# Moving part of a constant's addition from adding DMAs into the last layer of a graph network kernel

## The chip, the cores and the metric

The kernel runs on one core of a Trainium2 chip. The metric is the device time of one execution in microseconds, lower is better.

## The reference

Four layers of a graph network are applied to 100000 nodes of 128 float32 values, over 25000 edges that are sorted by destination. Each adds its result to x. Cut to what matters, the last one is:

```python
coef = jax.lax.rsqrt(deg[src] * deg[dst]) * edge_weights
msgs = x[src] * coef[:, None]
agg = jax.ops.segment_sum(msgs, dst, num_segments=n_nodes)
h = jax.nn.relu(agg @ W1 + b1)
return h @ W2 + b2
```

For a node without an incoming edge agg is 0, so layer 3 adds the same row, relu(b1) @ W2 + b2, to each of them. That row is the constant of this document. Only nodes at which an edge ends ("ends") need the whole computation.

## The kernel before, in words

The nodes are handled in 196 blocks of 128 partitions x 4 nodes (512 values, 256 KB; the last block has 40 partitions), the edges in 49 chunks of 512. The tensor `state3` in HBM holds x before layer 3, first for all nodes, behind them a row for each end.

Stages, with their place in the profile: the dense stage of layers 1 and 2 (`dense2_*`, with layer 1a's edges beside it, to about 1804 us), layer 1b (to 1871), layer 1c (to 2000), layer 2 over the edges (to 2455), layer 3 (to the end).

- **Dense stage.** VectorE makes a block's new x (`new_x`), SP stores it twice: `store_x3` to `state3` (L797) and `store_out` to the output (L803). Each store counts on one of four semaphores `dense_out`.
- **Constant.** The output then lacks the constant. GpSimd (POOL) adds it by DMAs that read, add and write the output: 49 of them, each over 4 blocks (1 MB). `add_early` (L824) issues 16 behind the dense stage, reading the pair of constant rows in `feat_cd`. `add_constant` (L833) issues 33 in layer 2, one behind the gathers of each chunk from 16 on, reading `wide`, a tile of the constant in `rows_ab`.
- **Layer 3.** POOL gathers a chunk's source rows from `state3` by four indirect DMAs (L1224) into one of four slots, freed by ScalarE's ReLU. VectorE takes statistics (L245), weighs the rows (L1418), TensorE turns them, VectorE sums along the edges by a scan over a mask (L574), TensorE and ScalarE apply W1, relu and W2, VectorE adds x (L1430) into `rows_o`. POOL scatters the result into the output by four indirect DMAs (L1397), eight chunks behind the gathers. SP loads masks (L554, four slots) and x rows (L1148).

Each engine works through its own list. `run_steps(count, stages)` writes the lists out: in step n it calls each stage (lag, f) with chunk n - lag, in the order in which the stages stand. Every engine waits on semaphores inside a stage, and nothing behind a waiting instruction on its engine goes ahead of it. The lists of layer 3 are:

```python
run_steps(CHUNKS, [(0, gather_of(...)), (8, scatter)])
run_steps(CHUNKS, [(0, mask_load(...)), (0, row_load(...))])
run_steps(CHUNKS, [(0, stats), (1, inverse), (3, sums), (0, variance), (1, shift), (2, weigh), (5, add)])
```

for POOL, SP and VectorE.

Of the kernel before, what the change touches and what calls it, by code (L numbers as in the profile page):

```python
# [36 lines left out]
def build_gnn(nc, x, src, dst, edge_weight, wself_t, wneigh_t, bias0, e1_src_t, e1_dst_t, e1_b, e1_g, e1_be,  # L37
              e2_t, e2_b, e2_g, e2_be, m1, m2, c1, c1_b, c2, c2_b, out):
    N = x.shape[0]
# [34 lines left out]
    with ExitStack() as ctx:  # L74
        def sb(name, shape, dt=F32):
            return ctx.enter_context(nc.sbuf_tensor(name, shape, dt))
# [224 lines left out]
        (l0_mm, d2_norm) = in_turn("l0_mm_and_later", CHUNKS, BLOCKS)  # L301
        (l0_ready,) = in_turn("l0_ready", CHUNKS)
        (l0_counts, d2_inv) = in_turn("l0_counts_and_later", CHUNKS, PAIRS)
        (scanned0, d2_x3, scanned1, scanned2, scanned3) = in_turn("scanned0_and_later", CHUNKS, BLOCKS, CHUNKS, CHUNKS, CHUNKS)
# [479 lines left out]
        def dense2_sync(sp, slow):  # L784
            def loads(t):
                for b in (2 * t, 2 * t + 1):
                    n = parts_of(b)
                    if b >= 12:
                        wait(sp, d2_x3, b - 11)
                    sp.dma_start(row_slots[b % 12][0:n].rearrange("p g d -> p (g d)"),  # L790
                                 state_blocks[b * P:b * P + n, :]).then_inc(dense_in[b % 12], 16)

            def store_x3(t):
                for b in (2 * t, 2 * t + 1):
                    n = parts_of(b)
                    wait(sp, d2_x3, b + 1)
                    sp.dma_start(state3_blocks[b * P:b * P + n, :], x3_slots[b % 4][0:n]).then_inc(dense_out[b % 4], 16)  # L797

            def store_out(t):
                for b in (2 * t, 2 * t + 1):  # L800
                    n = parts_of(b)
                    wait(sp, d2_x3, b + 1)
                    sp.dma_start(out_blocks[b * P:b * P + n, :], x3_slots[b % 4][0:n]).then_inc(dense_out[b % 4], 16)  # L803

            run_steps(PAIRS, [(0, loads), (5, store_x3), (5, store_out)] + slow, CHUNKS)
            for s in range(2):
                sp.wait_ge(l1_spilt[s], 16 * len(range(s, CHUNKS, 2)))
            for s in range(4):
                sp.wait_ge(dense_out[s], 48 * len(range(s, BLOCKS, 4)))
# [3 lines left out]
        WIDE_BLOCKS = -(-N // (4 * ROW))  # L813
        assert N % (4 * G) == 0 and WIDE_BLOCKS <= CHUNKS

        halves = feat_cd[:, 0:2].rearrange("p i f -> p (i f)").unsqueeze(1).to_broadcast([P, 2, 2 * ROW])

        def add_early(pool, c):

            if c == 0:  # L820
                pool.wait_ge(pair_made, 1)
                for s in range(4):
                    pool.wait_ge(dense_out[s], 48 * len(range(s, BLOCKS, 4)))
            pool.dma_start(out_wide[c * P:(c + 1) * P, :].rearrange("p (i f) -> p i f", i=2), halves,  # L824
                           accum_op=ALU.add).then_inc(constant_added, 16)

        def add_constant(pool, c):

            if c == EARLY_ADDS:
                pool.wait_ge(wide_made, 1)  # L830
            n = min(P, N // (4 * G) - c * P)
            if c < WIDE_BLOCKS:
                pool.dma_start(out_wide[c * P:c * P + n, :], wide[0:n, :], accum_op=ALU.add).then_inc(constant_added, 16)  # L833

        def d2_in(b):

# [2 lines left out]
        def dense2_vector(v, slow):  # L839
            nd = norm_d.begin("d2")  # L840

            def stats(t):
                for b in (2 * t, 2 * t + 1):
                    v.wait_ge(dense_in[b % 12], d2_in(b))
                    nd.moments(v, t, b % 2, row_slots[b % 12], parts_of(b))

            def centre(b):
                n = parts_of(b)
                nd.linked(v, b // 2, 2)
                if b >= 2:  # L850
                    wait(v, d2_turned, b - 1)
                mean2 = nd.small[0:n, (b // 2) % 4, 0, b % 2 * G:(b % 2 + 1) * G]
                v.scalar_tensor_tensor(na_h[0:n, b % 2], mean2.unsqueeze(2).to_broadcast([n, G, P]), -0.5,
                                       row_slots[b % 12][0:n, :, 0:P], ALU.mult, ALU.add).then_inc(d2_rows.sem, 1)

            def leak(b):
                n = parts_of(b)
                wait(v, d2_fifth, b + 1)
                v.tensor_tensor(leaky[b % 6][0:n], leaky[b % 6][0:n], banks[2 + b % 2][0:n, :], ALU.max).then_inc(d2_leaky.sem, 1)

            def clamp(t):
                wait(v, d2_root, t + 1)
                wait(v, nd.rooted, t + 1)
                v.scalar_tensor_tensor(len_small[:, t % 4, 1], nd.field(t, 3), 1e-12, len_small[:, t % 4, 1],
                                       ALU.mult, ALU.max).then_inc(d2_chain.sem, 1)

            def invert(t):
                wait(v, d2_chain, t + 1)
                v.reciprocal(len_small[:, t % 4, 1], len_small[:, t % 4, 1]).then_inc(d2_inv.sem, 1)

            def new_x(b):
                n, t = parts_of(b), b // 2
                wait(v, d2_inv, t + 1)
                if b >= 4:
                    v.wait_ge(dense_out[b % 4], 16 * len(range(b % 4, BLOCKS, 4)) + 32 * (b // 4))
# [353 lines left out]
        def layer2_pool(pool, nmax, rmax):  # L1229
# [11 lines left out]
                    pool.wait_ge(rows_found, 16 * TILES)  # L1241
                gather(c)

            assert (CHUNKS - FOUND - 1) * spread < FOUND
            run_steps(CHUNKS, [(0, found), (4, lambda c: add_constant(pool, c) if c >= EARLY_ADDS else None)])

        both_ends, h_n = feat_b4[:, 2:4], feat_cd

# [137 lines left out]

        l3_in, l3_rows, l3_out = Ring(gathered_a, 64, 2), Ring(rows_back, 16, 1), Ring(stored, 64, 1)

        def layer3_sync(sp):
            run_steps(CHUNKS, [(0, mask_load(sp, 1, scanned3, mask_in3)), (0, row_load(sp, lambda c: state3_ends[c].rearrange("p g d -> p (g d)"), l3_ready, l3_rows))])  # L1390

        def layer3_pool(pool, nmax, rmax):
            def scatter(c):
                s = c % 4
                wait(pool, l3_ready, c + 1)
                for g in range(G):
                    pool.indirect_dma_start(out=out, out_offset=index_of(end_t[:, 1, :], c, g),  # L1397
                                            in_=rows_o[:, s, g, 0:P], in_offset=None,
                                            bounds_check=nmax, oob_is_err=False).then_inc(l3_out[s], 16)

            pool.wait_ge(ends3_stored, 1)
            pool.wait_ge(constant_added, 16 * WIDE_BLOCKS)
            run_steps(CHUNKS, [(0, gather_of(pool, rmax, state3, P, l3_in, l3_rows_s)), (8, scatter)])
            l3_out.wait_all(pool)

        def layer3_vector(v):
# [17 lines left out]
            def add(c):  # L1424
                s = c % 4
                wait(v, l3_mm2, c + 1)
                l3_rows.wait(v, c)
                if c >= 4:
                    l3_out.wait(v, c - 4)
                v.tensor_tensor(rows_o[:, s, :, 0:P], rows4(banks[4 + c % 2][:, :]), rows4(x1_slots[s]), ALU.add).then_inc(l3_ready.sem, 1)  # L1430

            run_steps(CHUNKS, [(0, stats), (1, lambda c: ne.inverse(v, c)), (3, sums), (0, lambda c: ne.variance(v, c)),
                               (1, lambda c: ne.shift(v, c)), (2, weigh), (5, add)])

        def layer3_scalar(a):
            ne = norm_e.begin("l3")
# [499 lines left out]
```

## Time and profile before

| what | us |
|---|---|
| median of 3 runs | 2973.53 |
| lowest and highest of them | 2971.62, 2979.16 |
| the profiled execution's own time | 2981.33 |
| its span, first to last instruction | 2979.5 |
| VectorE busy | 2207.4 (74%) |
| POOL busy | 2171.9 (73%) |
| ScalarE busy | 1867.1 (63%) |
| TensorE matmul busy | 1848.7 (62%) |

The page describes one execution: busy time of each engine, the span in 40 slices, the chain of work that ended last, and groups of instructions with what ended the idle time before them. In rows, DVE is VectorE, ACT is ScalarE, PE is TensorE, SPq is an issue of a DMA by SP. "issue" is time in which an engine waited for nothing that the profile shows. A busy share is an average over stages with different limits, so stages are read apart, by windows.

### The profile page before, as it was taken

The numbers are of one execution on the slowest core, as the hardware profiler recorded it, in microseconds if no ns is written. First come the engines' busy times: TensorE is split into PE (matmuls) and PEld (weight loads), VectorE is DVE, ScalarE is ACT, GpSimd is POOL, SyncE is SP. The second block draws the span as 40 slices with busy tenths as digits, with TensorE's granted clock in tenths as the row PEclk, the third lists the DMA queues.
The fourth block names the chain that finished last, engine by engine and source line by source line (L and its number), as shares of the span: only waits on it lengthen the run. The fifth ranks groups of instructions, "written<-read, shape, count | busy, mean of one in ns | idle before, by whom it ended". The sixth has DMA issues, their size and how long they took to land. (4 is left out here: it accounts for less than half of the span.)

```text
span 2979.5 us, 41728 instructions
## 1 busy us (share of the span) xinstructions
PE 1848.7 (62%) x9549; PEld 1398.0 (47%) x9549; DVE 2207.4 (74%) x8785; ACT 1867.1 (63%) x5877; POOL 2171.9 (73%) x2020
## 2 busy tenths in 40 slices
PE   2768999876664666666666667345666654444453
PEld 1546766666664544544545442224555542222231
DVE  7998888876664999999999997676877764333332
ACT  1557999876663788887887887325766763222221
POOL 6775777788888777777777776756666637777776
PEclk9778999998987787887877878556878776555556
DMA  3768999766665788878887769983499983222222
GB/s 122 242 218 276 299 301 304 212 99 91 89 90 74 223 234 229 243 219 245 229 238 230 233 219 196 250 279 81 114 211 221 222 200 101 82 87 84 85 84 61
DMA packets 382387, 544.97 MB, mean 183 GB/s; under 512 B 66603, under 2 KB 195425, under 8 KB 377940
## 3 DMA queue, kind: packets, MB, share of 16 engines
q1 hardware_dynamic: 288382, 388.81, 42.7%
q0 software_dynamic: 93760, 153.49, 25.1%
q8 instruction: 80, 1.31, 0.2%
q14 instruction: 165, 1.35, 0.2%
HBM read 259.57 MB, written 284.10 MB: 182 GB/s over the span
## 5 line engine op out<-in xcount | busy, mean ns | idle before, releaser
L1224 POOL DMA_INDIRECT rows_ab<-state,src_row_t x392 | 399.2, 1018 | 226.8 <-issue 111.0
L773 POOL DMA_INDIRECT state<-rows_ab,end_t x196 | 305.7, 1560 | 59.8 <-issue 55.8
L245 DVE BATCH_NORM_STATS2 ne_stat<-rows_ab 128x6 f32<-128x128 f32 x392 | 85.3, 280 | 347.2 <-DMA rows_ab<-state,src_row_t 347.2
L942 PEld LDWEIGHTS bank<-m1w,feat_a 128*128 128x128 f32 x1568 | 235.4, 225 | 156.0 <-ACT feat_a L897 99.1
L942 PE MATMUL bank<-m1w,feat_a 128*128 128x128 f32 x1568 | 252.4, 313 | 83.6 <-ACT feat_a L897 73.8
L691 POOL DMA_INDIRECT src_row_t<-row_of,src_t x196 | 220.5, 1125 | 85.1 <-issue 65.5
L268 ACT ACTIVATE ne_small<-ne_small,eps_col 128x4 f32<-128x4 f32 (+1 forms) x147 | 43.4, 296 | 354.2 <-DVE ne_small L263 354.2
L969 POOL DMA_INDIRECT rows_o<-state,src_t x196 | 199.0, 1016 | 82.5 <-issue 48.9
L284 ACT ACTIVATE na_h<-xin,nd_small 128x128 f32<-128x128 f32 x528 | 233.5, 615 | 37.4 <-DVE nd_small L277 37.4
L606 POOL DMA_INDIRECT hidden<-e_rows,idx_t x196 | 195.4, 997 | 79.8 <-issue 59.5
L682 POOL DMA_INDIRECT row_of<-end_rows,end_t x196 | 204.8, 1045 | 59.7 <-issue 59.4
L583 POOL DMA_INDIRECT hidden<-in_x,dst_e_t x196 | 195.4, 997 | 71.0 <-issue 58.8
L1397 POOL DMA_INDIRECT out_x<-rows_o,end_t x196 | 199.3, 1017 | 59.7 <-issue 59.1
L979 POOL DMA_INDIRECT rows_o<-state,dst_t x196 | 199.0, 1015 | 59.8 <-issue 59.8
L655 PE MATMUL bank<-rows_ab,xin 128*128 128x196 f32 x784 | 170.0, 379 | 108.3 <-ACT xin L641 108.3
L1072 PE MATMUL bank<-feat_ends,e1s 128*128 128x512 f32 x98 | 99.3, 1116 | 216.0 <-issue 203.5
L655 PEld LDWEIGHTS bank<-rows_ab,xin 128*128 128x128 f32 x784 | 154.2, 221 | 119.7 <-ACT xin L641 119.7
L1379 PE MATMUL bank<-m1w,feat_a 128*128 128x128 f32 x392 | 108.6, 371 | 143.4 <-DVE feat_b L1274 143.4
L1459 PE MATMUL bank<-ident,na_h 128*128 128x128 f32 x196 | 52.2, 418 | 228.3 <-DVE na_h L1418 228.3
L245 DVE BATCH_NORM_STATS2 nd_stat<-xin 128x6 f32<-128x128 f32 x784 | 160.3, 277 | 1.6 <-DMA xin<-state 1.6
L284 ACT ACTIVATE na_h<-rows_ab,ne_small 128x128 f32<-128x128 f32 x392 | 160.8, 488 | 0.1
L1379 PEld LDWEIGHTS bank<-m1w,feat_a 128*128 128x128 f32 x392 | 83.9, 265 | 155.2 <-DVE feat_b L1274 155.2
(246 smaller groups left out, 6644.1 us busy)
## 6 DMA issues: line engine op xcount, KB each, us to landing
state<-rows_o SPq DMA_DIRECT2D x244, 260.0 KB, 3.9
state<-xin SPq DMA_DIRECT2D x195, 256.0 KB
out_x<-xin SPq DMA_DIRECT2D x195, 256.0 KB
rows_ab<-state SPq DMA_DIRECT2D x131, 260.0 KB, 4.5
xin<-in_x SPq DMA_DIRECT2D x131, 256.0 KB, 4.7
out_x<-rows_ab POOLq DMA_DIRECT2D x32, 1024.0 KB
mask<-mask_line SPq DMA_DIRECT2D x196, 128.0 KB, 4.0
xin<-state SPq DMA_DIRECT2D x98, 256.0 KB, 2.7
```

Source lines behind the costliest of these rows:

```text
L245: last = v.bn_stats(self.stat[0:parts, t % 4, at * G + g, :], rows[0:parts, g, 0:P])
L284: last = nc.scalar.activation(out[0:parts, g, :], rows[0:parts, g, 0:P], ACT.Relu, bias=self.small[0:parts, t % 4, 6, col:col + 1], scale= ...
L583: pool.indirect_dma_start(out=e_slots[s][:, g * P:(g + 1) * P], out_offset=None, in_=x, in_offset=index_of(dst_e_t[:, :], c, g)).then_inc( ...
L655: last = nc.tensor.matmul(pick_bank(c, g), hot[c % 2][k][:, g * P:(g + 1) * P], edge_table[:, k, :], start=(k == 0), stop=(k == 1))
L682: pool.indirect_dma_start(out=row_of, out_offset=index_of(end_t[:, 1, :], c, g), in_=end_rows[:, c * G + g:c * G + g + 1], in_offset=None, ...
L691: pool.indirect_dma_start(out=src_row_t[:, c * G + g:c * G + g + 1], out_offset=None, in_=row_of, in_offset=index_of(src_t[:, :], c, g), b ...
L773: pool.indirect_dma_start(out=state, out_offset=index_of(end_t[:, 0, :], c, g), in_=messages[c % 4][:, g, :], in_offset=None, compute_op=A ...
L942: last = nc.tensor.matmul(banks[2 + b % 2][0:n, g * P:(g + 1) * P], feat_a[:, b % 2, g * P:g * P + n], W["m1w"][:, :], start=True, stop=True)
L969: pool.indirect_dma_start(out=ends_s[:, s, g, :], out_offset=None, in_=state[0:N, :], in_offset=index_of(src_t[:, :], c, g), bounds_check= ...
L979: pool.indirect_dma_start(out=ends_d[:, s, g, :], out_offset=None, in_=state[0:N, :], in_offset=index_of(dst_t[:, :], c, g), bounds_check= ...
L1224: pool.indirect_dma_start(out=rows_ab[:, s, g, 0:width], out_offset=None, in_=source, in_offset=index_of(src_row_t[:, :], c, g), bounds_ch ...
L1397: pool.indirect_dma_start(out=out, out_offset=index_of(end_t[:, 1, :], c, g), in_=rows_o[:, s, g, 0:P], in_offset=None, bounds_check=nmax, ...
```

## The change

The last 80 blocks of the output (from `GROUND` = 116 on) are no longer stored by the dense stage nor covered by adding DMAs. 29 adding DMAs remain: 13 early, 16 in layer 2, one in every third chunk. In layer 3 SP loads these 80 blocks from `state3` in pairs, VectorE adds the constant (`ground`), and SP stores them to the output. Results of layer 3 are kept in `hidden`, and POOL's scatters all follow behind its last gather, after waits for the adds and for the 80 blocks' stores.

```diff
-        EARLY_MAPS, EARLY_ADDS = 8, 16
+        EARLY_MAPS, EARLY_ADDS = 8, 13
...
+        ADDS = 29
+        GROUND = 4 * ADDS
...
             def store_out(t):
                 for b in (2 * t, 2 * t + 1):
+                    if b >= GROUND:
+                        continue
...
-            run_steps(CHUNKS, [(0, found), (4, lambda c: add_constant(pool, c) if c >= EARLY_ADDS else None)])
+            def later_adds(c):
+                if c % 3 == 0 and EARLY_ADDS + c // 3 < ADDS:
+                    add_constant(pool, EARLY_ADDS + c // 3)
...
+            run_steps(CHUNKS, [(0, found), (4, later_adds)])
...
+        ground_slots = x1_slots[4:8] + [feat_cd[:, i] for i in range(4)]
...
+        def ground_pair(c):
+
+            return [j for j in (2 * c, 2 * c + 1) if GROUND + j < BLOCKS]
...
         def layer3_sync(sp):
-            run_steps(CHUNKS, [(0, mask_load(sp, 1, scanned3, mask_in3)), (0, row_load(sp, lambda c: state3_ends[c].rearrange("p g d -> p (g d)"), l3_ready, l3_rows))])
+            def ground_load(c):
+                for j in ground_pair(c):
+                    b, n = GROUND + j, parts_of(GROUND + j)
+                    if j >= 8:
+                        sp.wait_ge(dense_out[j % 4], ground_stored(j - 8))
+                    sp.dma_start(ground_slots[j % 8][0:n], state3_blocks[b * P:b * P + n, :]).then_inc(dense_in[4 + j % 8], 16)
+
+            def ground_store(c):
+                for j in ground_pair(c):
+                    b, n = GROUND + j, parts_of(GROUND + j)
+                    wait(sp, l3_ground, j + 1)
+                    sp.dma_start(out_blocks[b * P:b * P + n, :], ground_slots[j % 8][0:n]).then_inc(dense_out[j % 4], 16)
+
+            run_steps(CHUNKS, [(0, ground_load), (2, ground_store), (0, mask_load(sp, 1, scanned3, mask_in3)), (0, row_load(sp, lambda c: state3_ends[c].rearrange("p g d -> p (g d)"), l3_ready, l3_rows))])
...
             pool.wait_ge(ends3_stored, 1)
-            pool.wait_ge(constant_added, 16 * WIDE_BLOCKS)
-            run_steps(CHUNKS, [(0, gather_of(pool, rmax, state3, P, l3_in, l3_rows_s)), (8, scatter)])
+            run_steps(CHUNKS, [(0, gather_of(pool, rmax, state3, P, l3_in, l3_rows_s))])
+            pool.wait_ge(constant_added, 16 * ADDS)
+            for s in range(4):
+                pool.wait_ge(dense_out[s], ground_stored(BLOCKS - GROUND - 4 + s))
+            run_steps(CHUNKS, [(0, scatter)])
...
-                if c >= 4:
-                    l3_out.wait(v, c - 4)
-                v.tensor_tensor(rows_o[:, s, :, 0:P], rows4(banks[4 + c % 2][:, :]), rows4(x1_slots[s]), ALU.add).then_inc(l3_ready.sem, 1)
+                v.tensor_tensor(slice_of(hidden, c, ROW), banks[4 + c % 2][:, :], x1_slots[s], ALU.add).then_inc(l3_ready.sem, 1)
+
+            def ground(c):
+                for j in ground_pair(c):
+                    n = parts_of(GROUND + j)
+                    v.wait_ge(dense_in[4 + j % 8], ground_in(j))
+                    v.tensor_tensor(ground_slots[j % 8][0:n], ground_slots[j % 8][0:n], wide[0:n, 0:ROW], ALU.add).then_inc(l3_ground.sem, 1)
...
-                               (1, lambda c: ne.shift(v, c)), (2, weigh), (5, add)])
+                               (1, lambda c: ne.shift(v, c)), (2, weigh), (5, add), (4, ground)])
```

How the lists change at three places follows. SP at the start of layer 3, before (L1211 is the end of layer 2; xin at L1148 is the x rows):

```order
L1211 DMA state<-rows_o 512x1x128 x8
L554 DMA mask<-mask_line 128x512
L1148 DMA xin<-state 128x512
L554 DMA mask<-mask_line 128x512
L1148 DMA xin<-state 128x512
L554 DMA mask<-mask_line 128x512
L1148 DMA xin<-state 128x512
```

and of the changed kernel (L1422 are the loads and L1428 the stores of the pairs of blocks, L1155 the x rows; the semaphore `l0_mm_and_later` counts VectorE's sums, `d1_ready_and_later` its results of layer 3):

```order
L1422 DMA xin<-state 128x512 [waits dense_out0]
L1422 DMA xin<-state 128x512 [waits dense_out1]
L1428 DMA out_x<-feat_cd 128x512 [waits l0_mm_and_later] x2
L554 DMA mask<-mask_line 128x512 [waits scanned0_and_later]
L1155 DMA xin<-state 128x512 [waits d1_ready_and_later]
L1422 DMA xin<-state 128x512 [waits dense_out2]
L1422 DMA xin<-state 128x512 [waits dense_out3]
L1428 DMA out_x<-feat_cd 128x512 [waits l0_mm_and_later] x2
L554 DMA mask<-mask_line 128x512 [waits scanned0_and_later]
```

A mask's load stands behind two loads and two stores of its step. VectorE in one step of layer 3, changed kernel (L1461 is the weighting, L1471 the sum with x, L1477 the sums with the constant):

```order
L245 BN_STATS ne_stat<-rows_ab 128x6 [waits gathered2]
L245 BN_STATS ne_stat<-rows_ab 128x6 x3
L252 TENSOR_TENSOR ne_small<-ne_stat 128x2x4 [waits ne_chain]
L254 TENSOR_TENSOR ne_small<-ne_stat 128x4
L259 SCALAR_TENSOR_TENSOR ne_small<-ne_small 128x4 [waits ne_chain]
L273 RECIPROCAL ne_small<-ne_small 128x4 [waits ne_rooted]
L574 SCALAR_TENSOR_TENSOR feat_a<-mask,feat_a,bank 128x512 [waits d1_copied_and_later,scanned0_and_later,mask_landed3,edge_turned]
L263 SCALAR_TENSOR_TENSOR ne_small<-ne_small 128x4 [waits ne_chain]
L277 SCALAR_TENSOR_TENSOR ne_small<-ne_small 128x4 [waits ne_inverted]
L1461 TENSOR_TENSOR na_h<-na_h,coef_t 128x512 [waits edge_rows]
L1471 TENSOR_TENSOR hidden<-bank,xin 128x512 [waits rows_back1,d1_mm_and_later]
L1477 TENSOR_TENSOR feat_cd<-feat_cd,rows_ab 128x512 [waits dense_in8]
```

Two rows like the last one end each step from 4 to 43. POOL at the change from layer 2 to layer 3, before:

```order
L1224 DMA rows_ab<-state,src_row_t 128x130 x4
L833 DMA out_x<-rows_ab 128x2048 x4
L833 DMA out_x<-rows_ab 106x2048
L1224 DMA rows_ab<-state,src_row_t 128x128 x36
L1397 DMA out_x<-rows_o,end_t 100000x128 x4
L1224 DMA rows_ab<-state,src_row_t 128x128 x4
L1397 DMA out_x<-rows_o,end_t 100000x128 x4
```

and of the changed kernel:

```order
L1231 DMA rows_ab<-state,src_row_t 128x130 x12
L840 DMA out_x<-rows_ab 128x2048
L1231 DMA rows_ab<-state,src_row_t 128x130 x8
L840 DMA out_x<-rows_ab 128x2048
L1231 DMA rows_ab<-state,src_row_t 128x128 x196
L1437 DMA out_x<-hidden,end_t 100000x128 x196
```

All gathers of the layer stand ahead of all its scatters.

## Rows read from the trace of the kernel before

**Rows 1.** Page, parts 2 (40 slices, tenths) and 4 (chain that ended last).
```profile
DMA  3768999766665788878887769983499983222222
...
POOL rows_ab L1224 9%; POOL out_x L1397 7%; DMA mask<-mask_line 3%; DMA xin<-state 2%; POOL src_row_t L691 1%; DMA rows_ab<-state,src_row_t 1%; PE bank L1127 1%; PE bank L1379 1%; DVE ne_stat L245 1%; PE bank L1380 1%; PE bank L1381 1%; ACT square L1345 1%; ACT feat_cd L1337 0%; ACT na_h L284 0%; DVE rows_o L1303 0%
```

**Rows 2.** Groups of POOL in layer 3: count, busy us and mean ns, idle before and its releaser.
```profile
L1397 POOL DMA_INDIRECT out_x<-rows_o,end_t x196 | 199.3, 1017 | 59.7 <-issue 59.1 <-DMA out_x<-rows_o,end_t 0.6
L1224 POOL DMA_INDIRECT rows_ab<-state,src_row_t x196 | 198.6, 1013 | 99.2 <-issue 59.5 <-SPq L1215 39.7
```

**Rows 3.** Timeline of POOL, layer 3: start us, us, instruction, idle before it.
```profile
2455.73 1.13 POOL L1224 DMA_INDIRECT rows_ab<-state,src_row_t  x1 [39.69 <-SPq L1215]
...
2496.73 1.00 POOL L1224 DMA_INDIRECT rows_ab<-state,src_row_t  x1 [0.31 <-issue]
...
2970.66 0.98 POOL L1397 DMA_INDIRECT out_x<-rows_o,end_t  x1 [0.31 <-issue]
2971.95 0.98 POOL L1397 DMA_INDIRECT out_x<-rows_o,end_t  x1 [0.30 <-issue]
```

**Rows 4.** Timeline of all engines, one VectorE step without scatters beside it.
```profile
2499.32 0.87 DVE L245 BATCH_NORM_STATS2 ne_stat<-rows_ab 128x6 f32<-128x128 f32 x4 [1.20 <-DMA rows_ab<-state,src_row_t]
...
2500.69 1.28 DVE L574 TENSOR_TENSOR_SCAN feat_a<-mask,feat_a,bank 128x512 f32<-128x512 bf16 x1
...
2502.05 0.68 DVE L1418 TENSOR_TENSOR na_h<-na_h,coef_t 128x512 f32<-128x512 f32 x1
...
2502.65 0.68 DVE L1430 TENSOR_TENSOR rows_o<-bank,xin 128x512 f32<-128x512 f32 x1
...
2503.36 0.32 SPq L1148 DMA_DIRECT2D xin<-state  x1
...
2504.52 0.87 DVE L245 BATCH_NORM_STATS2 ne_stat<-rows_ab 128x6 f32<-128x128 f32 x4 [1.19 <-DMA rows_ab<-state,src_row_t]
```

**Rows 5.** Timeline of POOL, the early adds.
```profile
1803.54 17.71 POOL L824 DMA_DIRECT2D out_x<-feat_cd  x16 [15.99 <-DMA out_x<-xin]
```

**Rows 6.** Busy time by engine in layer 1b (last three: granted clock, DMA share, GB/s).
```profile
1810.00:1870.00 60.00, 50.00 (x98) 16.20 (x98) 54.95 (x87) 51.83 (x76) 48.41 (x49) 0.93 1.06 210
```

**Rows 7.** Chain of waits in layer 1c: start us, us, what.
```profile
1873.50 17.03 DMA mask<-mask_line
...
1891.96 0.60 DVE rows_o L1182
...
1892.94 8.35 DMA mask<-mask_line
...
1903.69 3.92 DMA mask<-mask_line
...
1913.85 5.83 DMA mask<-mask_line
```

**Rows 8.** Busy time by engine in layer 2, without and with adds.
```profile
2100.00:2170.00 70.00, 44.99 (x288) 40.90 (x288) 58.60 (x229) 53.90 (x207) 45.74 (x46) 0.83 0.47 115
...
2300.00:2400.00 100.00, 65.11 (x380) 61.04 (x380) 77.45 (x301) 67.87 (x258) 61.53 (x61) 0.77 0.99 225
```

**Rows 9.** The same, end of the dense stage.
```profile
1420.00:1780.00 360.00, 233.97 (x1274) 175.98 (x1273) 344.13 (x1435) 295.90 (x1184) 270.48 (x262) 0.80 0.76 230
```

**Rows 10.** The mask tile in layer 1c.
```profile
DMA to landing us min/median/max: 3.9/4.2/7.8
```

**Rows 11.** Timeline of SP's issues, layer 2 (9 chunks, then 27).
```profile
2096.56 0.52 SPq L1207 DMA_DIRECT2D xin<-state  x1
...
2168.69 0.52 SPq L1207 DMA_DIRECT2D xin<-state  x1
...
2407.11 0.52 SPq L1207 DMA_DIRECT2D xin<-state  x1
```

**Rows 12.** The mask tile in layer 3.
```profile
DMA to landing us min/median/max: 3.0/3.2/4.2
```

**Rows 13.** The tile row_before, 0.5 KB loads.
```profile
DMA to landing us min/median/max: 1.9/2.0/2.1
```

More of the change, by code:

```diff
@@ L300, in build_gnn @@
         (l1_turned_d, l2_turned_d) = in_turn("edge_turned_d", CHUNKS, CHUNKS)
-        (l0_mm, d2_norm) = in_turn("l0_mm_and_later", CHUNKS, BLOCKS)
+        (l0_mm, d2_norm, l3_ground) = in_turn("l0_mm_and_later", CHUNKS, BLOCKS, BLOCKS)
         (l0_ready,) = in_turn("l0_ready", CHUNKS)
@@ L776, in scatter0_pool, with stored_of @@
             l0_out.wait_all(pool)
+        ADDS = 29
+        GROUND = 4 * ADDS
+        def stored_of(b):
+            at = b // 4
+            return 16 * (len(range(b % 4, BLOCKS, 4)) + at + min(at, ADDS))
         len_small = sb("len_small", [P, 4, 2, 2 * G])
@@ L808, in dense2_sync @@
             for s in range(4):
-                sp.wait_ge(dense_out[s], 48 * len(range(s, BLOCKS, 4)))
+                sp.wait_ge(dense_out[s], stored_of(BLOCKS + s))
         wide = rows_ab[:, 4:8].rearrange("p i g d -> p (i g d)")[:, 0:4 * ROW]
         out_wide = out.rearrange("(a g) d -> a (g d)", g=4 * G)
-        WIDE_BLOCKS = -(-N // (4 * ROW))
-        assert N % (4 * G) == 0 and WIDE_BLOCKS <= CHUNKS
+        assert N % (4 * G) == 0 and BLOCKS % 4 == 0
         halves = feat_cd[:, 0:2].rearrange("p i f -> p (i f)").unsqueeze(1).to_broadcast([P, 2, 2 * ROW])
@@ L822, in add_early @@
                 for s in range(4):
-                    pool.wait_ge(dense_out[s], 48 * len(range(s, BLOCKS, 4)))
+                    pool.wait_ge(dense_out[s], stored_of(BLOCKS + s))
             pool.dma_start(out_wide[c * P:(c + 1) * P, :].rearrange("p (i f) -> p i f", i=2), halves,
@@ L830, in add_constant @@
                 pool.wait_ge(wide_made, 1)
-            n = min(P, N // (4 * G) - c * P)
-            if c < WIDE_BLOCKS:
-                pool.dma_start(out_wide[c * P:c * P + n, :], wide[0:n, :], accum_op=ALU.add).then_inc(constant_added, 16)
+            pool.dma_start(out_wide[c * P:(c + 1) * P, :], wide[:, :], accum_op=ALU.add).then_inc(constant_added, 16)
         def d2_in(b):
@@ L874, in new_x @@
                 if b >= 4:
-                    v.wait_ge(dense_out[b % 4], 16 * len(range(b % 4, BLOCKS, 4)) + 32 * (b // 4))
+                    v.wait_ge(dense_out[b % 4], stored_of(b))
                 for g in range(G):
@@ L1242, in found @@
                 gather(c)
-            assert (CHUNKS - FOUND - 1) * spread < FOUND
-            run_steps(CHUNKS, [(0, found), (4, lambda c: add_constant(pool, c) if c >= EARLY_ADDS else None)])
+            def later_adds(c):
+                if c % 3 == 0 and EARLY_ADDS + c // 3 < ADDS:
+                    add_constant(pool, EARLY_ADDS + c // 3)
+            assert (CHUNKS - FOUND - 1) * spread < FOUND and 3 * (ADDS - EARLY_ADDS) <= CHUNKS
+            run_steps(CHUNKS, [(0, found), (4, later_adds)])
         both_ends, h_n = feat_b4[:, 2:4], feat_cd
@@ L1387, in build_gnn, with ground_in, ground_stored @@
         l3_in, l3_rows, l3_out = Ring(gathered_a, 64, 2), Ring(rows_back, 16, 1), Ring(stored, 64, 1)
-        def layer3_sync(sp):
-            run_steps(CHUNKS, [(0, mask_load(sp, 1, scanned3, mask_in3)), (0, row_load(sp, lambda c: state3_ends[c].rearrange("p g d -> p (g d)"), l3_ready, l3_rows))])
+        ground_slots = x1_slots[4:8] + [feat_cd[:, i] for i in range(4)]
+        def ground_in(j):
+            slot = 4 + j % 8
+            earlier = 32 * len(range(slot, BLOCKS, 12)) + (16 * len(range(slot, CHUNKS, 8)) if slot < 8 else 0)
+            return earlier + 16 * (j // 8) + 16
+        def ground_stored(j):
+            return stored_of(BLOCKS + j % 4) + 16 * (j // 4) + 16
+        def ground_pair(c):
+            return [j for j in (2 * c, 2 * c + 1) if GROUND + j < BLOCKS]
+        def layer3_sync(sp):
+            def ground_load(c):
[10 more added lines that the diff above has]
+            run_steps(CHUNKS, [(0, ground_load), (2, ground_store), (0, mask_load(sp, 1, scanned3, mask_in3)), (0, row_load(sp, lambda c: state3_ends[c].rearrange("p g d -> p (g d)"), l3_ready, l3_rows))])
         def layer3_pool(pool, nmax, rmax):
@@ L1397, in scatter @@
                     pool.indirect_dma_start(out=out, out_offset=index_of(end_t[:, 1, :], c, g),
-                                            in_=rows_o[:, s, g, 0:P], in_offset=None,
+                                            in_=slice_of(hidden, c * G + g, P), in_offset=None,
                                             bounds_check=nmax, oob_is_err=False).then_inc(l3_out[s], 16)
             pool.wait_ge(ends3_stored, 1)
-            pool.wait_ge(constant_added, 16 * WIDE_BLOCKS)
-            run_steps(CHUNKS, [(0, gather_of(pool, rmax, state3, P, l3_in, l3_rows_s)), (8, scatter)])
+            run_steps(CHUNKS, [(0, gather_of(pool, rmax, state3, P, l3_in, l3_rows_s))])
[3 more added lines that the diff above has]
+            run_steps(CHUNKS, [(0, scatter)])
             l3_out.wait_all(pool)
```

## The prediction

> **What bounds the kernel now.** I read the page first: its chain of waits ends with a long run of POOL, gathers at L1224 and scatters at L1397, and its row of DMA shares falls to 2 and 3 tenths over the last sixth of the span [rows 1]. So the end of the program isn't short of DMA, it is short of POOL. The groups of instructions of the last stage (layer 3, from 2455.7 us) say the same: 196 gathers and 196 scatters of about 1.01 us, each with 0.30 us of "issue" before it, fill the stage, and POOL waits for almost nothing else once the stage has begun [rows 2]. It runs from 2455.73 to the last scatter at 2971.95, which takes 0.98 us, and the span ends 6.6 us after that at 2979.5: 523.8 us in all [rows 3].
>
> Then I looked at how fast the other engines can follow when gathers stand alone. They do so for the first nine chunks of layer 3, since scatters lag by eight. One step of VectorE there lasts 5.20 us from one chunk's statistics to the next (2499.32 to 2504.52), of which 1.19 us is waiting for the gather [rows 4]. The work between is 1.37 us ahead of the scan (2499.32 to 2500.69) and 2.64 us from the scan's start to the end of the sum (2500.69 to 2502.65 plus 0.68). VectorE keeps up, with 1.19 us to spare.
>
> Ahead of layer 3 two stages are short of DMA. The adds issued at 1803.54 [rows 5] keep the 16 DMA engines full (share 1.06) through layer 1b [rows 6], and the first masks of layer 1c take 17.03 and 8.35 us to be there where a later one takes 3.92 [rows 7]. In layer 2 the DMA share is 0.47 without adds and 0.99 with one in each chunk [rows 8]. In the dense stage of layers 1 and 2 VectorE is busy for 344 of 360 us [rows 9], so what is taken from its stores is worth nothing there.
>
> **The change, part by part.**
>
> *Dense stage.* 80 stores of 256 KB go from SP's queue. VectorE sets that stage [rows 9] and hides them: 0. POOL's wait for the last stores before the first add was 15.99 us and was ended by such a store [rows 5]; the state3 stores issued about 1 us earlier on the same queue remain, so 1 us.
>
> *Early adds, 16 to 13.* One price for 1 MB: the adds start at 1803.54; the mask issued at 1892.94 still took 8.35 us and the one at 1903.69 took 3.92, so I put the end of the adds at about 1893: 5.6 us each [rows 5, 7]. Three are 17 us. The two slow masks lost 17.03 + 8.35 - 2 x 4.2 = 17 us [rows 7, 10]. I take 15 of it, bounds 8 and 17, as the new backlog would still reach some us into the stage, which starts at 1871.
>
> *Layer 2, 33 adds to 16.* The load of one chunk was issued at 2096.56, of the ninth after it at 2168.69: 8.01 us a chunk without adds. From there 27 chunks to 2407.11: 8.83 us with an add in each [rows 11]. So an add costs 0.82 us where the DMA engines are full. If it cost the same now, 17 adds fewer would give 14 us; if with one add in three chunks the engines no longer fill and it costs nothing, 33 x 0.82 = 27. Working out the share (0.47 plus 5.6 us in 24) gives 0.70, so some cost and not all: 18.
>
> *Layer 3, VectorE.* 80 sums of 128x512, two in each step from 4 to 43. Nearest row: the weighting of the same size, 0.68 us [rows 4]. With 1.36 us more, a step has 1.37 + 2.64 + 1.36 = 5.37 us of work against 5.20 of gathers. By itself that is 40 x 0.17 = 7 us, and the cover of 1.19 us is gone.
>
> *Layer 3, SP.* This is the term that decides. SP's program now puts in step c: loads of pair c, stores of pair c - 2, mask c, rows c. The stores wait for VectorE's sums of pair c - 2, which VectorE makes as the last thing in its step c + 2 (it lags by 4). The next step, c + 3, opens with statistics and then wants mask c for its scan. Before, mask c was issued three steps ahead of its scan; now it can't be issued before the very end of the step ahead of it. A ring of four masks is worth nothing, as SP stands in front of it. So one step becomes a closed round:
> - from the end of VectorE's last sum to mask's issue: 0.38 us, as in layer 1c, where a store stands between in the same way (1891.96 + 0.60 to 1892.94) [rows 7];
> - the mask's landing: 4.2 us, the median of layer 1c, where each mask is issued right behind a 256 KB store [rows 10]; ends 3.2, layer 3's own masks with nothing ahead [rows 12], and 5.83, a slow one in layer 1c [rows 7];
> - 0.06 us until the scan starts; 2.64 us to the end of the sum; 1.36 us for two sums more [rows 4].
>
> Together 8.64 us a step, with the ends 7.6 and 10.3. The statistics (1.37 us) lie beside the landing. Loads for pairs are issued a step and more ahead, gathers run up to four chunks ahead: neither is in the round.
>
> The Trainium skill, "DMA: Bandwidth & Descriptors", section "Anatomy of one DMA — SWDGE (gpsimd) path", fits a DMA's time as some 2.0 us plus its bytes at 436 GB/s, so about 2.3 us for this mask; by it the round would be some 6.7 us. That fit is for DMAs of the other kind of queue, and no row of a 128 KB mask here is below 3.0 us [rows 12], so the sum stays with the rows.
>
> *Layer 3, POOL.* Scatters no longer stand between gathers; they follow all of them. Time from the stage's start: step 7 began at 43.6 us [rows 3, 4], so step 4 at 28.0, and the first pair's sums end at 28.0 + 1.37 + 2.0 + 1.36 = 32.7. The last pair's end 39 rounds later. Then one more mask behind a store (4.6), its scan to sum (2.6), and in step 45 the statistics, scan and shift (2.7) and the ReLU that frees the last slot (2.0): 12; the last chunk's gathers (4 x 1.30): 5.2. Then 196 scatters at 1.29 [rows 3], 252.8, and the 6.6 us tail. Layer 3 = 32.7 + 39p + 17.2 + 252.8 + 6.6 = 309.3 + 39p. With p = 8.64: 646.3, against 523.8: **122 us slower**. Before, the other engines' work lay beside POOL's 253 us of scatters; now POOL idles 3.4 us a step among the gathers and does the scatters afterwards with nothing beside them.
>
> *Sum:* 122 - 1 - 15 - 18 = +88 us. The profiled execution took 2981.33 us (span 2979.5), 7.8 us over the median of the runs, 2973.53. I take the difference onto the median: 2973.5 + 88 = 3061, rounded 3060.
>
> **The rivals.**
> - *A, masks are in time* (faster): the scan never waits for a mask, and layer 3's gathers run at VectorE's 5.37 us. For it: the masks were always early before [rows 4]. Against: SP's order. It decides below p = (523.8 + 34 - 309.3) / 39 = 6.4 us. At 5.37 layer 3 takes 518.7, 5 less than before: 2973.5 - 5 - 34 = 2934.
> - *B, a quick mask*: the round is there, but the mask lands in 2.0 us, like the smallest DMA whose landing the trace shows [rows 13]. p = 6.4, +1 from no change: 2975. The skill's fit named above tends this way. Against: 3.0 us is the least for a mask.
> - *C, the mask queues behind two stores*, 512 KB, besides gathers: landing 5.8, p = 10.3, layer 3 711: +187 - 34 = 3127.
> - *D, the gains ahead don't come*: the masks and loads of layers 1c and 2 find another wait (1, 8 and 14 us instead): 2973.5 + 122 - 23 = 3073, inside the range.
>
> **How the numbers follow.** The forecast with its ends 7.6 and 9.5 has 0.79, C 0.10, A 0.06, B 0.05. About 0.3% (9 us) is what a measurement can tell from no change. Low end: p = 7.6 with the full gains (1, 17, 27): 605.7 - 523.8 - 45 = +37, 3010. High end: C's 3127. B's band straddles no change. Faster 0.07, same 0.04, slower 0.89.
>
> **What would show it.** In the changed profile: VectorE's scan in layer 3 idle some 3 us a step, released by the mask, in steps 5 to 44; mask landings of about 4.2 us; gathers spaced 8.6 us a chunk with POOL waiting for ReLU; then 196 scatters without a wait; layer 3 some 645 us long. In layer 2, a chunk near 8.2 us and a DMA share near 0.7; in layer 1c, no mask of 17 us. If instead the scan's wait is short and gathers run every 5.4 us, A is right and my reading of SP's order wrong. If the stages ahead aren't some 34 us shorter, the price of an add was wrong.

## The result and the profile after

| | before | after |
|---|---|---|
| median of 4 runs each, us | 2976.35 | 3101.49 |
| lowest and highest | 2971.62, 2982.01 | 3096.48, 3105.49 |
| span of the profiled execution | 2979.5 | 3094.7 |

The change makes the kernel slower by 4.2% (ratio 1.042, 95% interval 1.0403 to 1.0436), by 125 us on the medians. The prediction had 3060 us, 88 slower, in a range of 3010 to 3127. Of the two profiled executions, the one before lay 5 us above its median (2981.33) and the one after 5 us below (3096.48), so the spans below differ by 115 us and not by 125.

The page of the changed kernel, its part 1 head, the rows of POOL and DMA in 40 slices, and the chain of waits by engine:

```profile
span 3094.7 us, 41870 instructions
...
POOL 6775777788887777777777768576764544446776
...
DMA  4769999665655888888655588756766455654111
...
DMA 10%; POOL 9%; DVE 7%; issue 6%; PE 5%; ACT 3%; SPq 1%; DVEq 0%; ACTq 0%; POOLq 0%
```

The rows of POOL and of the chain in the kernel before:

```profile
POOL 6775777788888777777777776756666637777776
...
POOL 17%; issue 7%; DMA 6%; PE 4%; DVE 3%; ACT 2%; SPq 0%; DVEq 0%; ACTq 0%; POOLq 0%
```

The chain's largest share is now DMA, and POOL's row falls to 4 tenths in layer 3, where it had stood at 7, then rises to 7 again with a DMA share of 1 tenth beside it. The end of the program is in two parts: slow gathers, then scatters with nothing beside them.

The marks of the stages are in POOL's timeline: the first early add, the first instruction of layer 2, the first gather of layer 3:

```profile
1800.51 14.41 POOL L833 DMA_DIRECT2D out_x<-feat_cd  x13 [14.54 <-DMA state<-xin]
...
1990.32 1.00 POOL L691 DMA_INDIRECT src_row_t<-row_of,src_t  x1 [21.71 <-SPq L1167]
...
2419.55 1.07 POOL L1231 DMA_INDIRECT rows_ab<-state,src_row_t  x1 [42.97 <-SPq L1222]
```

| stretch, us | before | after | difference | predicted |
|---|---|---|---|---|
| to the first early add | 1803.5 | 1800.5 | -3.0 | -1 |
| to the start of layer 2 (layers 1b and 1c) | 198.3 | 189.8 | -8.5 | -15 |
| layer 2 | 453.9 | 429.2 | -24.7 | -18 |
| layer 3 | 523.8 | 675.2 | +151.4 | +122 |
| span | 2979.5 | 3094.7 | +115.2 | +88 |

Before, layer 2 started at 2001.82 and layer 3 at 2455.73 [rows 3].

So the stages ahead gave the 36 us that the sum had at 34, and layer 3 took 29 us more than the sum had. These are differences of two single profiles. In the other runs, stages with the same code differ by up to 5 us ahead of the first early add (1798.03 to 1802.53), by 2 us in layers 1b and 1c (189.1 to 191.3, and 198.3 to 200.6 with the code before) and by 7 to 9 us in layer 2 (428.1 to 436.9, and 447.2 to 453.9). Layer 3 is far beyond that. Where in layer 3? The groups of POOL's instructions there, with the idle time ahead of them:

```profile
L1231 POOL DMA_INDIRECT rows_ab<-state,src_row_t x196 | 204.4, 1043 | 251.9 <-ACT na_h L284 161.2 <-issue 47.7 <-SPq L1222 43.0
L1437 POOL DMA_INDIRECT out_x<-hidden,end_t x196 | 192.9, 984 | 59.8 <-issue 58.5 <-DVE hidden L1471 0.6 <-DMA out_x<-hidden,end_t 0.6
```

The scatters run without a wait, 1.29 us each. The gathers, which before had no wait but their issue [rows 2], wait 161 us for ScalarE's ReLU (na_h). What ScalarE waits for in turn is in the chain of waits; two rounds of it (start, duration, what):

```profile
2602.88 0.34 SPq L1428
...
2603.26 5.03 DMA mask<-mask_line
...
2608.37 0.16 DVE feat_a L574
...
2609.78 0.60 DVE na_h L1461
2610.38 0.60 DVE hidden L1471
2610.98 1.21 DVE xin L1477 x2
...
2612.21 0.34 SPq L1428
...
2612.59 5.12 DMA mask<-mask_line
...
2617.79 0.16 DVE feat_a L574
```

The round is the one of the prediction: the store's issue (2602.88), 0.38 us on the mask's issue with a landing of 5.03 us, the scan (2608.37), then weighting, sum with x, two sums with the constant, and again the store. From scan to scan 9.42 us. The mask tile, the idle time of VectorE that it ended (us, times), and its landing:

```profile
  DMA mask<-mask_line: 160.3, 39
...
DMA to landing us min/median/max: 3.0/5.0/5.8
```

39 waits of 4.1 us, one in each step, and a landing of 5.0 us where layer 1c had 4.2 [rows 10] and layer 3 before had 3.2 [rows 12]. TensorE has no piece in this round, and its granted clock in the stage (0.55 from 2600 to 2700 us) is the one of the kernel before (0.55 there too), so it isn't the clock.

### The profile page after: what moved, and what is told of

Its sections match the earlier page's. It is cut to its first block and busy times, and to the rows that moved or that the text cites. A ratio compares the mean times of both kernels' runs of the same rounds, so it can differ in the third digit from the quotient of the medians.

```text
span 3094.7 us, 41870 instructions
## 1 busy us (share of the span) xinstructions
PE 1833.2 (59%) x9549; PEld 1384.2 (45%) x9549; DVE 2251.9 (73%) x8865; ACT 1865.9 (60%) x5877; POOL 2151.7 (70%) x2000
## 3 DMA queue, kind: packets, MB, share of 16 engines
q14 instruction: 166, 1.36, 0.2%
## 5 line engine op out<-in xcount | busy, mean ns | idle before, releaser
L949 PEld LDWEIGHTS bank<-m1w,feat_a 128*128 128x128 f32 x1568 | 235.6, 225 | 155.5 <-ACT feat_a L904 100.6
L949 PE MATMUL bank<-m1w,feat_a 128*128 128x128 f32 x1568 | 252.5, 313 | 83.1 <-ACT feat_a L904 73.7
L574 DVE TENSOR_TENSOR_SCAN feat_a<-mask,feat_a,bank 128x512 f32<-128x512 bf16 x96 | 122.8, 1280 | 183.8 <-DMA mask<-mask_line 160.3
L682 POOL DMA_INDIRECT row_of<-end_rows,end_t x196 | 200.6, 1024 | 59.7 <-issue 59.7
L1437 POOL DMA_INDIRECT out_x<-hidden,end_t x196 | 192.9, 984 | 59.8 <-issue 58.5
L1390 PE MATMUL bank<-m1w,feat_a 128*128 128x128 f32 x392 | 101.9, 351 | 140.0 <-DVE feat_b L1285 140.0
L284 ACT ACTIVATE nb_h<-rows_o,ne_small 128x128 f32<-128x128 f32 x392 | 156.6, 505 | 0.0
```

Source lines behind the costliest of these rows:

```text
L284: last = nc.scalar.activation(out[0:parts, g, :], rows[0:parts, g, 0:P], ACT.Relu, bias=self.small[0:parts, t % 4, 6, col:col + 1], scale= ...
L682: pool.indirect_dma_start(out=row_of, out_offset=index_of(end_t[:, 1, :], c, g), in_=end_rows[:, c * G + g:c * G + g + 1], in_offset=None, ...
L949: last = nc.tensor.matmul(banks[2 + b % 2][0:n, g * P:(g + 1) * P], feat_a[:, b % 2, g * P:g * P + n], W["m1w"][:, :], start=True, stop=True)
```

## The experiments

All ratios are to the kernel before, measured beside it on the same chip. "Round" is the time of one step in layer 3, worked out as in the prediction from the stage's length: (length - 309.3) / 39. The mean from scan to scan over 34 steps in the middle of the stage is a little less: 9.25 us in the changed kernel, 5.50 in e1, 7.10 in e4, 8.28 in e5 and 5.85 in e6.

**e1, masks first.** Only the order of SP's stages in layer 3:

```diff
-            run_steps(CHUNKS, [(0, ground_load), (2, ground_store), (0, mask_load(...)), (0, row_load(...))])
+            run_steps(CHUNKS, [(0, mask_load(...)), (0, row_load(...)), (0, ground_load), (2, ground_store)])
```

> The changed kernel, with SP's list of layer 3 in another order: mask and x rows first in each step, then the loads and the stores of the pairs. Mask c + 1 is then issued behind the stores that wait for VectorE's step c + 2, and needed in step c + 4: a whole step of lead. Theory (the wait of SP for VectorE's last sums, standing ahead of the mask, closes a round of 9.4 us): the scan no longer waits for a mask, a step falls to VectorE's own 5.4 us, layer 3 from 675 to about 520 us, the whole to about 2945 us, 1% faster than before the change. Rival (the pairs' DMA traffic or VectorE's sums set the step, whatever the order): layer 3 stays above 600 us and the whole above 3030.

Measured: 2950.75 us, ratio 0.9905 (0.9886 to 0.9924). The 150 us between this and the changed kernel hang on the order of four stages in one list. Timeline of VectorE and SP in two steps:

```profile
2599.14 1.28 DVE L574 TENSOR_TENSOR_SCAN feat_a<-mask,feat_a,bank 128x512 f32<-128x512 bf16 x1
...
2601.73 1.28 DVE L1477 TENSOR_TENSOR feat_cd<-feat_cd,rows_ab 128x512 f32<-128x512 f32 x2
...
2602.44 0.94 SPq L1428 DMA_DIRECT2D out_x<-feat_cd  x2
...
2603.42 0.49 SPq L554 DMA_DIRECT2D mask<-mask_line  x1
...
2605.43 1.28 DVE L574 TENSOR_TENSOR_SCAN feat_a<-mask,feat_a,bank 128x512 f32<-128x512 bf16 x1
...
2607.95 1.28 DVE L1477 TENSOR_TENSOR xin<-xin,rows_ab 128x512 f32<-128x512 f32 x2
...
2609.65 0.46 SPq L554 DMA_DIRECT2D mask<-mask_line  x1
...
2611.21 1.28 DVE L574 TENSOR_TENSOR_SCAN feat_a<-mask,feat_a,bank 128x512 f32<-128x512 bf16 x1
```

From scan to scan 6.29 and 5.78 us here; over 34 steps 5.50, and 5.65 by the formula from the stage's length, 530 us (2418.55 to 2948.1). The mask issued at 2603.42 is not for the scan 2 us later but for the next one. Its landing and the idle time that it ended:

```profile
  DMA mask<-mask_line: 2.0, 4
...
DMA to landing us min/median/max: 3.1/6.0/7.3
```

The landing has become longer than in the changed kernel (6.0 us against 5.0), and it costs 2.0 us in all in place of 160. The theory holds; its size of 5.4 us a step was a little low. POOL's gathers show why:

```profile
L1231 POOL DMA_INDIRECT rows_ab<-state,src_row_t x196 | 208.1, 1062 | 101.8 <-issue 59.2 <-SPq L1222 42.0 <-ACT na_h L284 0.6
```

They wait 0.6 us for ReLU, so POOL bounds the stage again, but one takes 1.06 us where the kernel before had 1.01 [rows 2]. Four of them with their issue make 4 x (1.062 + 0.302) = 5.46 us a chunk.

**e2, scatters last alone.** The kernel before, with the results kept in `hidden` and all scatters behind all gathers:

```diff
-            run_steps(CHUNKS, [(0, gather_of(pool, rmax, state3, P, l3_in, l3_rows_s)), (8, scatter)])
+            run_steps(CHUNKS, [(0, gather_of(pool, rmax, state3, P, l3_in, l3_rows_s))])
+            run_steps(CHUNKS, [(0, scatter)])
```

> The kernel before, with one part of the change alone: results of layer 3 kept in hidden, all scatters behind all gathers; constant, stores and adds as before. Theory (the reordering itself costs nothing, as POOL issues the same 392 DMAs without a wait): gathers every 5.2 us a chunk, then scatters at 1.29 us, layer 3 about 519 us against 523.8, the whole 2971 us, 0.2% less than before. Rival (the engines can't follow gathers at 5.2 us a chunk over 49 chunks, and POOL's idle time among gathers is lost, as nothing fills it): a step of 5.5 us or more, layer 3 over 533 us, the whole over 2985.

Measured: 2971.76 us, ratio 0.9978 (0.9965 to 0.9991), layer 3 519.7 us. POOL's groups in it:

```profile
L1224 POOL DMA_INDIRECT rows_ab<-state,src_row_t x200 | 202.4, 1012 | 103.0 <-issue 60.3 <-SPq L1215 40.5 <-ACT na_h L284 2.2
L1397 POOL DMA_INDIRECT out_x<-hidden,end_t x196 | 193.0, 985 | 59.8 <-issue 59.2 <-DMA out_x<-hidden,end_t 0.6
```

The window takes in the last four gathers of layer 2 (200 in place of 196), and the 2.2 us for ReLU are theirs. The idle time of layer 3's own 196 is their issue and the wait for the stage's start. Moving the scatters is free by itself: with them last, a slow gather phase is no longer hidden, but they are not a cost of their own.

**e3, no pairs.** The changed kernel with `ground_load`, `ground`, `ground_store` and POOL's wait for them taken out:

```diff
-            run_steps(CHUNKS, [(0, ground_load), (2, ground_store), (0, mask_load(...)), (0, row_load(...))])
+            run_steps(CHUNKS, [(0, mask_load(...)), (0, row_load(...))])
...
-                               (1, lambda c: ne.shift(v, c)), (2, weigh), (5, add), (4, ground)])
+                               (1, lambda c: ne.shift(v, c)), (2, weigh), (5, add)])
```

> The changed kernel without the pairs' loads, sums and stores in layer 3; the last 80 blocks of the output are left out (but for rows that scatters write). Theory: layer 3 about 518 us, the stages ahead 36 us shorter than before the change, the whole about 2943 us; what lies between this and the changed kernel, 157 us, is the price of the pairs as they are ordered there. Rival (part of the loss comes from scatters that stand last): layer 3 over 533 us here too.

Measured: 2945.96 us, ratio 0.9886 (0.9863 to 0.9909), layer 3 517.5 us (2424.30 to 2941.8). Its gathers:

```profile
L1231 POOL DMA_INDIRECT rows_ab<-state,src_row_t x196 | 195.9, 999 | 101.5 <-issue 59.4 <-SPq L1222 42.1
```

Two things follow. The pairs as ordered in the change cost 156 us. And ordered as in e1 they cost 5 us of the whole and 12 of layer 3 (529.5 against 517.5; layer 2 happened to be longer in e3's profile): 160 DMAs of 256 KB and 80 sums of VectorE nearly vanish beside the gathers. The 12 us are POOL's: its gathers are busy for 195.9 us here and 208.1 in e1. The size is rough: e7 and e8 below have e1's code in layer 3, and their profiles have 533.9 and 526.2 us for it, with gathers busy for 212.5 and 202.6. Whether VectorE's sums or the pairs' traffic lengthen the gathers no run here tells apart.

**e4 and e5, what stands ahead of the mask.** In both the round stays closed. e4 waits for both sums, issues the mask, then both stores; e5 puts one store ahead and one behind:

```diff
+            def ground_wait(c):
+                if ground_pair(c):
+                    wait(sp, l3_ground, max(ground_pair(c)) + 1)
...
-            run_steps(CHUNKS, [(0, ground_load), (2, ground_store), (0, mask_load(...)), (0, row_load(...))])
+            run_steps(CHUNKS, [(0, ground_load), (2, ground_wait), (0, mask_load(...)), (2, ground_store), (0, row_load(...))])
```

> The changed kernel, SP waits for both sums of the pair, issues the mask, and only then the pair's stores. The round stays closed, but no store is issued between the wait and the mask. If the landing of 5.0 us (4.2 in my sum) is that long because the mask stands behind two stores of 256 KB in the queue: landing 3.2 us, a step of 3.2 + 0.1 + 0.1 + 3.9 = 7.3 us, layer 3 about 595 us, the whole about 3020. If it is the load of the DMA engines in general: landing 5.0, a step of 9.0, layer 3 about 660, the whole about 3086.

> The changed kernel, SP's order in layer 3: first store of the pair, wait for the second sum, mask, second store. One store of 256 KB stands ahead of the mask, as in layer 1c, in place of two (changed kernel, landing 5.0, step 9.4 us) or none (e4, landing 3.0, step 7.1). Theory (what stands ahead in the queue sets the landing): landing about 4.1 us, a step of 0.1 + 4.1 + 0.1 + 3.9 = 8.2 us, the whole 3008 + 40 x 1.1 = 3052 us. Rival (only the wait for the second store's issue counts, and the landing is bound by something else): landing 3.0 or 5.0, the whole near 3010 or 3085.

e4 measured 3008.03 us, ratio 1.0093 (1.007 to 1.0117); e5 3065.55 us, ratio 1.0302 (1.0273 to 1.033). The mask tile in layer 3 of e4:

```profile
  DMA mask<-mask_line: 72.7, 38
...
DMA to landing us min/median/max: 2.9/3.0/3.6
```

and of e5:

```profile
  DMA mask<-mask_line: 120.0, 38
...
DMA to landing us min/median/max: 3.7/4.4/5.2
```

| kernel | stores ahead of the mask | landing, median | layer 3 | round | whole |
|---|---|---|---|---|---|
| e4 | 0 | 3.0 | 587.2 | 7.1 | 3008 |
| e5 | 1 | 4.4 | 637.0 | 8.4 | 3066 |
| changed | 2 | 5.0 | 675.2 | 9.4 | 3101 |

The same DMAs move in all three; only their order differs. e4 came out 12 us under what I expected and e5 14 us over, most of it by landings of 3.0 and 4.4 in place of 3.2 and 4.1 (some 8 and 12 us over 39 rounds). It isn't the load of the DMA engines in general: their share from 2600 to 2700 us is 0.75 in e4, 0.65 in e5 and 0.62 in the changed kernel, highest where the landing is shortest. The landing follows the number of stores in the queue ahead, and the rest of the round stays at 4.0 to 4.4 us. The Trainium skill, "DMA: Bandwidth & Descriptors", section "Queues, rings and completion order", says that each DMA engine takes the descriptors of a ring in their order; by that rule the mask waits behind the stores of its own queue, and the trace agrees with 3.0, 4.4 and 5.0 us. The estimate of 2.3 us that the prediction drew from the Trainium skill's fit, which is for the other kind of queue, isn't reached in any of them: 2.9 us is the least.

**e6, stores a step later.** `(2, ground_store)` becomes `(3, ground_store)` in SP's list, all else as in the change.

> The changed kernel with the pairs' stores at lag 3 in place of 2 in SP's list; all else, the two stores right ahead of each mask too, stays. Mask c then stands behind VectorE's step c + 1, not c + 2: one step of lead. Theory (lead, not the place of the stores in the queue, decides): no round, a step of 5.5 us as in e1, the whole within 5 us of e1's 2951. Rival (stores right ahead of a mask delay it by more than the lead): the step stays over 6 us, the whole above 2975.

Measured: 2964.43 us, ratio 0.9962 (0.9941 to 0.9982). Layer 3 takes 538.5 us, a round of 5.9. The round of 9.4 is gone, so lead is what mattered most: two stores still stand right ahead of each mask, whose median landing is 5.3 us. But it is 14 us over e1, not within 5, so my expectation was too good. SP's timeline:

```profile
2601.47 0.90 SPq L1428 DMA_DIRECT2D out_x<-xin  x2
...
2602.42 0.49 SPq L554 DMA_DIRECT2D mask<-mask_line  x1
...
2602.95 1.11 SPq L1155 DMA_DIRECT2D xin<-state  x1
...
2605.70 1.17 SPq L1422 DMA_DIRECT2D xin<-state  x2
...
2606.91 0.90 SPq L1428 DMA_DIRECT2D out_x<-feat_cd  x2
...
2607.86 0.48 SPq L554 DMA_DIRECT2D mask<-mask_line  x1
```

The loads at 2605.70 start 1.6 us after SP had issued what stands ahead of them, the x rows (2602.95 + 1.11). They wait for `dense_out`, the landing of the stores of the pair four steps back, which at lag 3 were issued only one step before, at 2601.47. So the loads stand waiting ahead of the next stores and the next mask, and VectorE waits 23.0 us for masks in this stage against 2.0 in e1. That this wait is the store's landing I read from SP's list and the timeline; it wasn't tried by itself.

**e7 and e8, the price of an adding DMA.** Both are e1 with another number of adds: e7 leaves out the 16 in layer 2, e8 has 5 early and 24 in layer 2, one in every second chunk.

```diff
-        EARLY_MAPS, EARLY_ADDS = 8, 13
+        EARLY_MAPS, EARLY_ADDS = 8, 5
...
-                if c % 3 == 0 and EARLY_ADDS + c // 3 < ADDS:
-                    add_constant(pool, EARLY_ADDS + c // 3)
+                if c % 2 == 0 and EARLY_ADDS + c // 2 < ADDS:
+                    add_constant(pool, EARLY_ADDS + c // 2)
```

> Kernel e1 (masks first) without the 16 adds in layer 2; 64 blocks of the output lack the constant, that part is left out. It prices the 16 adds that the change keeps. Theory from the changed trace (7.96 us a chunk with an add in every third, against 8.01 without adds before): they cost nothing, the whole within 4 us of e1's 2951. Rival (0.82 us each, as where one stood in every chunk): 13 us less, 2938.

> Kernel e1 with the 29 adds split otherwise: 5 early and 24 in layer 2, one in every second chunk. Theory: the DMA share of layer 2 rises from 0.68 to 0.47 + 5.6/16 = 0.82, still short of full, so the adds cost little (under 4 us), and layer 1c loses its last slow mask (7.95 us against 4.2) and some of the traffic after it: 3 to 8 us less ahead. Together 0 to 6 us under e1's 2951. Rival (an add costs 0.82 us from the first on): 8 more in layer 2 cost 7 us, no gain.

e7 measured 2948.72 us, ratio 0.9902 (0.9874 to 0.9931); e8 2949.72 us, ratio 0.9914 (0.9891 to 0.9937). Neither can be told from e1 by its ratio. e7 bears out that the 16 adds cost next to nothing: it is 2 us under e1, not 13. Layer 2 by windows (the last columns are clock, DMA share, GB/s), e7, then e8:

```profile
2100.00:2300.00 200.00, 128.88 (x820) 118.24 (x820) 169.07 (x653) 149.88 (x573) 123.12 (x123) 0.82 0.48 117
```

```profile
2100.00:2300.00 200.00, 128.06 (x779) 118.87 (x780) 166.95 (x642) 149.74 (x572) 139.21 (x136) 0.81 0.80 180
```

| kernel | adds in layer 2 | DMA share beside them | layer 2, us |
|---|---|---|---|
| e7 | none | 0.48 | 426.1 |
| e1 | 16, one in 3 chunks | 0.68 | 428.1 |
| changed | 16, one in 3 chunks | 0.69 | 429.2 |
| e8 | 24, one in 2 chunks | 0.80 | 432.2 |
| e2 | 33, one in each of the last 33 chunks | 0.99 | 447.2 |
| before | 33, one in each of the last 33 chunks | 0.99 | 453.9 |

The last two have the same code in this stage and differ by 7 us, and e3, with the code of e1 there, had 436.9, 9 more. So the 6 us between e7 and e8 can't be told from nothing. The 33 adds cost 21 to 28 us against e7, which is clear of that. Not only the number changes between the rows, but also how closely the adds stand: with one in each chunk the DMA engines are full (0.99), and each add costs the 0.82 us of [rows 11]; with one in two chunks they aren't (0.80), and 24 of them cost 6 us, no more than the spread. No run has 33 adds spread over all chunks. POOL's issue of e8's early adds:

```profile
1800.79 5.62 POOL L833 DMA_DIRECT2D out_x<-feat_cd  x5 [14.52 <-DMA state<-xin]
```

From there to layer 2's start at 1987.46 it is 186.7 us, against 189.8 with 13 and 198.3 with 16: leaving out three adds gave 8.5 us, leaving out another eight only 3.1. In e8 that gain and the 4 us more in layer 2 about cancel, so the small gain that its theory expected over e1 isn't shown.

## Why the prediction came out as it did

- **Which stage, which wait: right.** SP's list puts each mask behind stores that wait for VectorE's last sums of the step before; VectorE's next scan wants that mask. The chain of waits after shows this round, and e1 opens it by order alone: 150 us.
- **The mask's landing: mis-sized.** The term was 4.2 us, taken from layer 1c, where one store stands ahead. Here two stand ahead, and it is 5.0. The issue, scan and sums, 4.44 us in my sum, were 4.3 to 4.4. So the round was 9.3 to 9.4 in place of 8.64. Counted from scan to scan (9.26), 39 rounds make up 24 of the 29 us by which layer 3 was missed (646 against 675). I had counted the number of stores only for the rival C, at 5.8 us, which was too much by as much as 4.2 was too little. So the cause is C's, two stores ahead, at a smaller price than C had. That the round still fell under the forecast's end of 9.5 was luck of the number: that end was not drawn with two stores in mind. e5, with one store, measured 4.4 and a round of 8.4, where the row applied.
- **The formula 309.3 + 39p: 5 us short.** With p as the mean from scan to scan over the 40 steps up to 2819.24, 9.26 us, it gives 670 for 675.2. e2 comes out the same way: 5.27 us a step gives 515 for 519.7.
- **Scatters last at no cost of their own: right** (e2, 0.2% faster). VectorE's 80 sums were put at 7 us: e1 against e3 has 5 for the whole and 12 for layer 3. The size is near, but not by the step that the sum names: VectorE's 5.37 us was to outlast the gathers' 5.20, and in e1 the gathers themselves grew to 5.46 us a chunk.
- **Dense stage: 3.0 us for 1.** POOL's wait ahead of the adds fell from 15.99 us, ended by a store of the output, to 14.54, ended by a state3 store: 1.5 us, near the 1 of the sum. The other 1.5 us are within what single profiles differ by: e2, with the stage as it was before, begins its adds at 1801.21.
- **Early adds: -8.5 for -15.** The chain of waits in layer 1c, start, duration, what:

```profile
1869.38 7.95 DMA mask<-mask_line
...
1881.49 4.07 DMA mask<-mask_line
...
1896.40 5.44 DMA mask<-mask_line
...
1904.25 5.07 DMA mask<-mask_line
```

  The first mask's 17.03 us has become 7.95 and the second's 8.35 has become 4.07 [rows 7], 13.4 us less, and the stage shortens by 8.5. What VectorE waited for masks from 1871 to 2000 us (us, times), before and after:

```profile
  DMA mask<-mask_line: 33.4, 26
```

```profile
  DMA mask<-mask_line: 24.0, 24
```

  That is 9.4 us less, near the 8.5. The term was mis-sized: the sum took the time from a mask's issue to its landing as lost, but part of it lies beside work of VectorE. In the 17.03 us from the mask's issue at 1873.50 VectorE ran two scans of the layer, at 1878.87 and 1885.61. Later masks, at 5.44 and 5.07 us, are no slower than the slow one before (5.83 [rows 7]).
- **Layer 2: -24.7 for -18.** The loads that begin and end 38 steps of it:

```profile
2068.87 0.52 SPq L1214 DMA_DIRECT2D xin<-state  x1
...
2371.33 0.52 SPq L1214 DMA_DIRECT2D xin<-state  x1
```

  That is 7.96 us a step, as quick as the 8.01 without adds before [rows 11] and the 7.92 of the same 38 steps in e7, at a DMA share of 0.69. By windows, layer 2 and layer 3:

```profile
2200.00:2300.00 100.00, 64.80 (x410) 60.63 (x411) 82.47 (x321) 74.03 (x281) 66.81 (x64) 0.83 0.69 164
...
2600.00:2700.00 100.00, 55.63 (x163) 31.55 (x164) 55.05 (x165) 27.77 (x66) 45.15 (x44) 0.55 0.62 181
```

  Of the two bounds, 14 if an add keeps its price and 27 if it costs nothing, the second was nearer. The stages ahead gave 36 us for 34 only because two misses cancel: 6.5 us too little in layers 1b and 1c, 6.7 too much in layer 2. The second row shows that the DMA engines aren't full in the round either (0.62): it is a chain of waits one behind the other, not a lack of bandwidth.

Rival A (masks in time) is what e1 makes of the kernel, and its condition was right too: the order of SP's list. It had the price of the whole at 2934 and of layer 3 at 518.7; e1 measured 2951 and 529.5, as its gathers grew longer. It is the best complete version found, 0.95% faster than the kernel before; e8 can't be told from it. Rival B's mask of 2.0 us was never seen: the least landing of a mask in the runs is 2.9.

## What to carry to other kernels

A queue's issuing engine is an ordered list. Before a step that waits for a late result (a store) is put into it, look at what stands behind, and how far ahead of its use that is issued: a ring of four slots gives no lead if the loads that fill it stand behind a wait for the end of the step before. Put loads that free slots allow ahead of stores that wait. And price a DMA by whether the engines are full where it runs: 24 adds of 1 MB, one in every second chunk, cost about 6 us, hardly more than nothing, and 33 in the last 33 chunks, where they filled the engines, 21 to 28.

## What the runs showed of the hardware that was not expected

- The landing of a 128 KB load right behind other DMAs of the same queue: 3.0 us with none ahead, 4.4 behind one store of 256 KB, 5.0 behind two (the first of these issued 0.6 us before the second), and 6.0 behind two in e1, where the DMA share is 0.96 and 316 GB/s move (2500 to 2600 us).
- Adding DMAs of 1 MB in layer 2 cost about 0.25 us each at a DMA share of 0.80 (24 of them, e8 against e7, within the spread of single profiles), and 0.6 to 0.8 us each where they bring the share to 0.99 (33 of them, e2 and the kernel before against e7).
- POOL's scatters take 1.29 us each, issue included, wherever they stand last, and 1.32 among the gathers of the kernel before (199.3 us busy and 59.1 of issue over 196, [rows 2]). Its gathers go from 1.30 us (e3) to 1.36 (e1, 208.1 us busy and 59.2 of issue over 196) when the pairs are moved beside them; e8 and e7, with the same code there, have 1.33 and 1.39.
